# Cross-attention stage: the bank of the layer-norm transposes, the place of the projections and of the normalising pass

**Profiler page.** One profiled execution on the slowest core, in us unless ns is written; L12 is line 12 of the kernel. 1 busy time (PEld: TensorE's weight loads), 2 busy tenths in 40 slices (PEclk: granted clock), 3 DMA queues, 4 the chain that ended last, 5 costly groups with the idle time before them and its releaser, 6 DMA issues. The chain is left out here.

```text
span 3677.3 us, 56515 instructions
## 1 busy us (share of the span) xinstructions
PE 3459.3 (94%) x20624; PEld 2810.6 (76%) x20624; DVE 2278.5 (62%) x5002; ACT 1497.9 (41%) x3973; POOL 1177.4 (32%) x1036
## 2 busy tenths in 40 slices
PE   5999995999999969999999969999999699999998
PEld 4667674888888857888888858888888588888887
DVE  5787874899999974333322249999999543322231
ACT  4666663555555543111111135555555321111111
POOL 2443432555555520111111145555555011111111
PEclk7999997999999989999999989999999899999999
DMA  5022223111121123111111131112111331111111
GB/s 133 15 70 63 69 66 132 47 59 59 58 67 61 56 81 95 63 63 63 63 63 63 52 104 58 59 58 76 58 59 51 94 130 55 58 57 57 58 63 52
DMA packets 215591, 249.21 MB, mean 68 GB/s; under 512 B 32761, under 2 KB 142594, under 8 KB 215317
## 3 DMA queue, kind: packets, MB, share of 16 engines
q1 hardware_dynamic: 215317, 245.61, 20.6%
HBM read 138.17 MB, written 90.61 MB: 62 GB/s over the span
## 5 line engine op out<-in xcount | busy, mean ns | idle before, releaser
L1690 DVE SCALAR_TENSOR_TENSOR u_full<-banks,b_cols,gate 128x512 f32<-128x512 f32 (+1 forms) x176 | 132.1, 750 | 889.7 <-ACT gate L1632 792.9
L45 PE MATMUL banks<-fxT_h,w_h 128*128 128x512 f32 (+1 forms) x1408 | 558.8, 397 | 4.7 <-DVE fxT_l L1682 4.7
L47 PE MATMUL banks<-fxT_h,w_l 128*128 128x512 f32 (+1 forms) x1408 | 558.1, 396 | 0.0
L46 PE MATMUL banks<-fxT_l,w_h 128*128 128x512 f32 (+1 forms) x1408 | 556.8, 395 | 0.0
L1632 ACT ACTIVATE gate<-banks,b_cols 128x512 f32<-128x512 f32 (+1 forms) x176 | 121.2, 688 | 1029.0 <-PE banks L47 1029.0
L1026 POOL TENSOR_TENSOR rn<-ssq,neg_half 128x8 f32<-128x8 f32 x128 | 210.9, 1647 | 409.0 <-DVE ssq L1298 402.5
L45 PE MATMUL banks<-wqkv_h,hT_h 128*128 128x512 f32 x768 | 323.3, 421 | 16.5 <-DVE wqkv_l L1285 16.5
L1339 DVE TENSOR_SCALAR prob<-prob,rc 128x384 f32<-128x384 f32 (+2 forms) x512 | 315.6, 658 | 9.1
L45 PEld LDWEIGHTS banks<-fxT_h,w_h 128*128 128x128 f32 (+1 forms) x1408 | 260.8, 185 | 75.1 <-DVE fxT_l L1682 10.8
L1234 ACT ACTIVATE pT_h<-banks 128x384 fp32r<-128x384 f32 (+2 forms) x512 | 213.7, 469 | 255.3 <-PE banks L1123 254.2
L1545 POOL TENSOR_TENSOR f_x<-f_x,f_res 128x512 f32<-128x512 f32 x64 | 80.6, 1292 | 726.5 <-DVE f_res L1706 726.5
(11 more groups left out here) (170 smaller groups left out, 8189.0 us busy)
## 6 DMA issues: line engine op xcount, KB each, us to landing
y_in<-y_rows SPq DMA_DIRECT2D x64, 256.0 KB, 2.9
z_rows<-y_in SPq DMA_DIRECT2D x64, 256.0 KB, 2.0
f_res<-z_rows SPq DMA_DIRECT2D x16, 1024.0 KB, 5.6
f_x<-x_rows SPq DMA_DIRECT2D x16, 1024.0 KB, 8.1
y_rows<-f_res SPq DMA_DIRECT2D x16, 1024.0 KB, 4.3
out_rows<-f_x SPq DMA_DIRECT2D x16, 1024.0 KB, 4.8
w_ffn_stage<-in_w SPq DMA_DIRECT2D x30, 512.0 KB, 4.8
x_in<-in_x SPq DMA_DIRECT2D x10, 1024.0 KB, 6.7
```

The costliest lines, as they stand in the source:

```text
L45: pe.matmul(out, a_h, b_h, start=start, stop=False)
L46: pe.matmul(out, a_h, b_l, start=False, stop=False)
L47: return pe.matmul(out, a_l, b_h, start=False, stop=stop)
L1690: e.scalar_tensor_tensor(out=u_full[r, m % 2, :], in0=ps[r, 2 * (m % 2), :], scalar=b1[r, m, 0:1], in1=gate[r, :], op0=ALU.add, op1=ALU.mu ...
```

**Starting point.**

| what | value |
|---|---|
| time, median of 3 runs | 3681.16 us (3679.16 to 3682.94) |
| time of the profiled execution | 3679.16 us |
| its span | 3677.3 us |
| PE busy over the span | 3459.3 us (94%) |
| DVE busy | 2278.5 us (62%) |
| ACT busy | 1497.9 us (41%) |
| POOL busy | 1177.4 us (32%) |
| cross-attention stage, 110 to 560 us: PE / DVE / ACT busy | 415.1 / 365.9 / 289.3 us of 450 |

**Task.**

```python
# x: (2, 2048, 512) f32, ctx: (2, 154, 512) f32; 16 heads of 32
def xattn(query, key, value, Wq, bq, Wk, bk, Wv, bv, Wo, bo):
    q = (query @ Wq.T + bq).reshape(b, -1, H, HD).transpose(0, 2, 1, 3)
    k = (key @ Wk.T + bk).reshape(b, -1, H, HD).transpose(0, 2, 1, 3)
    v = (value @ Wv.T + bv).reshape(b, -1, H, HD).transpose(0, 2, 1, 3)
    scores = jnp.einsum('bhqd,bhkd->bhqk', q, k) / jnp.sqrt(jnp.float32(HD))
    attn = jax.nn.softmax(scores, axis=-1)
    out = jnp.einsum('bhqk,bhkd->bhqd', attn, v)
    return out.transpose(0, 2, 1, 3).reshape(b, -1, D) @ Wo.T + bo
x = x + xattn(_layernorm(x), ctx, ctx, Wq, bq, Wk, bk, Wv, bv, Wo, bo)
x = x + ffn(_layernorm(x), ...)      # two layers of local attention and feed-forward
```

**Change tried.**

- The transposes of xn, which shared banks 4 and 5 with the transposes of probabilities in one rotation of turns, go to bank 7 with the queries and projections. Each waits for the eviction of what stood in bank 7. Three of the four now stand behind the values of their step instead of in front of them.
- The transposes of probabilities alternate over banks 4 and 5 by themselves, so each waits for the eviction of the one two steps back.
- Projections 1 and 2 stand in front of the values of their step instead of behind them.
- VectorE's four passes that write y_t stand together at step (1, 2), instead of two there and two at step (2, 2).

```diff
--- before.py
+++ after.py
@@ -305,17 +305,6 @@
     K_LOADED, V_LOADED = 16 * 2 * QUAD, 16 * 2 * len(segments)
     LEAD = 1 + GT
     OWN_BEFORE, OWN_FIRST, OWN = 2 * LEAD + GT + 1, LEAD + NS, LEAD + NS + 2 * GT
-    X_SLOT = {(1, 3): 0, (1, 4): 1, (2, 0): 2, (2, 1): 3}
-
-    def turn(q, k, x):
-
-        return QK * q + k + sum((a, b) < (q, k) for a, b in X_SLOT) + x
-
-    def in_turn(n):
-
-        return next((QK * q + k, X_SLOT[q, k] if x else None) for q in range(DC) for k in range(QK) for x in range(2)
-                    if (not x or (q, k) in X_SLOT) and turn(q, k, x) == n)
-
     wq, wo, k_bd, v_bd, x_in, ld_x = (keep[name] for name in ("wq", "wo", "k_bd", "v_bd", "x_in", "ld_x"))
 
     with ExitStack() as st:
@@ -478,26 +467,13 @@
 
             @block.tensor
             def _(e):
-                def transpose_x(it, k, bank):
+                def transpose_x(it, k, bank, free):
 
                     e.wait_ge(dv_xn, GT * it + GT)
+                    free()
                     for tt in range(GT):
                         last = e.transpose(ps[:, bank, tt * P:(tt + 1) * P], xn[:, tt, k * P:(k + 1) * P], ident[:])
                     last.then_inc(pe_x, 1)
-
-                def bank_of_turn(it, n, last_group):
-
-                    if last_group:
-                        e.wait_ge(dv_t, max(NM * it + n - 1, 0))
-                    elif n < 2:
-                        e.wait_ge(dv_t, max(NM * it + n - 1, 0))
-                    else:
-                        m, c = in_turn(n - 2)
-                        if c is None:
-                            e.wait_ge(dv_t, NM * it + m + 1)
-                        else:
-                            e.wait_ge(dv_x, DC * (it + 1) + c + 1)
-                    return 4 + n % 2
 
                 def queries(c, free):
                     free()
@@ -521,15 +497,15 @@
                                             [x[r, c % DC, :, :].rearrange("p a s -> p (a s)") for x in k_bd], True, True)
                     last.then_inc(pe_s, 1)
 
-                def transpose_p(it, m, last_group):
+                def transpose_p(it, m):
                     c, k = divmod(m, QK)
                     if k == 0:
 
                         e.wait_ge(pl_p, NS * it + GT * (c + 1))
 
-                    bank = bank_of_turn(it, m if last_group else turn(c, k, 0), last_group)
+                    e.wait_ge(dv_t, max(NM * it + (m - 1), 0))
                     for tt in range(GT):
-                        last = e.transpose(ps[0:rows_of[k], bank, tt * P:(tt + 1) * P],
+                        last = e.transpose(ps[0:rows_of[k], 4 + m % 2, tt * P:(tt + 1) * P],
                                            prob[:, c % 2, tt, k * P:k * P + rows_of[k]], ident[:])
                     last.then_inc(pe_t, 1)
 
@@ -562,6 +538,9 @@
                     def w_out(n):
                         return lambda: e.wait_ge(dv_x1, GT * it + (n - GT))
 
+                    def x_out(n):
+                        return lambda: e.wait_ge(dv_x, DC * it + (DC + n))
+
                     def reloaded(half, loaded):
 
                         if s == 0 or g.last:
@@ -572,18 +551,21 @@
                             m = QK * q + k
                             if k < GT - 1 and not (g.last and q == DC - 1):
                                 scores(it, q + 1, k + 1)
-                            transpose_p(it, m, g.last)
-                            if (q, k) in X_SLOT and not g.last:
-                                transpose_x(it + 1, X_SLOT[q, k], bank_of_turn(it, turn(q, k, 1), False))
+                            transpose_p(it, m)
                             if (q, k) == (0, 1):
                                 queries(2, q_out(2))
+                            elif (q, k) == (0, 3) and not g.first:
+                                project(1, TURNS, w_out(1))
+                            elif (q, k) == (0, 4) and not g.first:
+                                project(2, TURNS, w_out(2))
                             elif (q, k) == (1, 0) and not g.first:
                                 project(3, TURNS, w_out(3))
                             elif (q, k) == (1, 2):
                                 queries(3, q_out(3) if g.first else w_out(4))
+                            elif (q, k) == (2, 1) and not g.last:
+                                transpose_x(it + 1, 3, TURNS, x_out(3))
                             elif (q, k) == (2, 2) and not g.last:
-                                e.wait_ge(dv_x, DC * it + 2 * DC)
-                                queries(0, q_out(4))
+                                queries(0, x_out(4))
                             elif (q, k) == (3, 2) and not g.last:
                                 queries(1, q_out(5))
                             if k == 0 and not (g.first and q == 0):
@@ -603,14 +585,18 @@
                             if (q, k) == (0, 2) and not g.first:
                                 e.wait_ge(dv_o, DC * it)
                                 project(0, TURNS, q_out(3))
-                            elif (q, k) in ((0, 3), (0, 4)) and not g.first:
-                                project(k - 2, TURNS, w_out(k - 2))
+                            elif (q, k) == (1, 3) and not g.last:
+                                transpose_x(it + 1, 0, TURNS, q_out(4))
+                            elif (q, k) == (1, 4) and not g.last:
+                                transpose_x(it + 1, 1, TURNS, x_out(1))
+                            elif (q, k) == (2, 0) and not g.last:
+                                transpose_x(it + 1, 2, TURNS, x_out(2))
 
                 def nothing():
                     pass
 
                 for k in range(DC):
-                    transpose_x(0, k, k)
+                    transpose_x(0, k, k, nothing)
                 queries(0, lambda: e.wait_ge(dv_x, DC))
                 for half in ld_k:
                     e.wait_ge(half, K_LOADED)
@@ -648,10 +634,10 @@
                                            bias=nmx[:, n, r:r + 1], scale=SCALE, accum_out=sm[:, n, r:r + 1])
                     ins.then_inc(ac_exp, 1)
 
-                def hi_p(it, m, bank):
+                def hi_p(it, m):
                     k = m % QK
                     e.wait_ge(pe_t, NM * it + m + 1)
-                    e.activation(pT[0][0:rows_of[k], k, :], ps[0:rows_of[k], bank, :], ACT.Copy).then_inc(ac_t, 1)
+                    e.activation(pT[0][0:rows_of[k], k, :], ps[0:rows_of[k], 4 + m % 2, :], ACT.Copy).then_inc(ac_t, 1)
 
                 def hi_o(it, c):
 
@@ -667,9 +653,10 @@
                                 hi_o(it, q - 1)
                             if k == (2 if q == 0 else 3) and (q < 2 or not g.last):
                                 hi_q(it, q + 2)
-                            hi_p(it, QK * q + k, 4 + (QK * q + k if g.last else turn(q, k, 0)) % 2)
-                            if (q, k) in X_SLOT and not g.last:
-                                hi_x(it + 1, X_SLOT[q, k], 4 + turn(q, k, 1) % 2)
+                            hi_p(it, QK * q + k)
+                            x_of = {(1, 3): 0, (1, 4): 1, (2, 0): 2, (2, 1): 3}.get((q, k))
+                            if x_of is not None and not g.last:
+                                hi_x(it + 1, x_of, TURNS)
                             if k < GT - 1 and more:
                                 exps(it, q + 1, k + 1)
                             if k == GT and not (g.last and q >= DC - 2):
@@ -741,10 +728,10 @@
                     e.wait_ge(ac_exp, NS * it + (GT * c + tt + 1))
                     e.reciprocal(rc[:, n, :], sm[:, n, :]).then_inc(dv_rc, 1)
 
-                def lo_p(it, m, bank):
+                def lo_p(it, m):
                     k = m % QK
                     e.wait_ge(ac_t, NM * it + m + 1)
-                    e.tensor_tensor(pT[1][0:rows_of[k], k, :], ps[0:rows_of[k], bank, :],
+                    e.tensor_tensor(pT[1][0:rows_of[k], k, :], ps[0:rows_of[k], 4 + m % 2, :],
                                     pT[0][0:rows_of[k], k, :].bitcast(F32), ALU.subtract).then_inc(dv_t, 1)
 
                 def lo_o(it, c):
@@ -793,17 +781,17 @@
                                 lo_o(it, q - 1)
                             if k < GT and more:
                                 recip(it, q + 1, k)
-                            lo_p(it, QK * q + k, 4 + (QK * q + k if g.last else turn(q, k, 0)) % 2)
-                            if (q, k) in X_SLOT and not g.last:
-                                lo_x(it + 1, X_SLOT[q, k], 4 + turn(q, k, 1) % 2)
+                            lo_p(it, QK * q + k)
+                            if x_of is not None and not g.last:
+                                lo_x(it + 1, x_of, TURNS)
                             if k == GT and not (g.last and q >= DC - 2):
                                 maxima(it, q + 2, 0)
                             if (q, k) in ((0, 1), (0, 2)) and not g.last:
                                 normalise(it + 1, g.slot(1), (0, 1) if k == 1 else (2, 3))
```

(4 more changed lines are left out.)

**Effect.** Change in run time: +0.82%.

The changed kernel takes 3710.88 us (median of 6 runs, 3706.96 to 3716.14) against 3680.59 us for the kernel before (median of 6). The ratio is 1.0082, with a 95% interval of 1.0068 to 1.0094: 30 us slower. The profiled execution took 3710.49 us, with a span of 3708.7 us.

What follows compares the result with a forecast made beforehand. The cross-attention stage (110 to 560 us) was taken as TensorE's work plus its waits. Added waits of about 2 us in each of six groups, less slack given back, made +10 us: 3691 us, range 3674 to 3706.

Steps and rivals of the forecast that it cites:

- The expected +10 us: Whole kernel: about +2 us in each of six groups, less some slack that later waits on exponentials give back.
- the term of the projections: Project 1, directly behind a 0.6 us transpose, waits for x_in's addition (0.69 us): +0.4 us a group.
- later waits on exponentials: Cross-attention stage: slack in these TensorE waits gives back some of the added time, leaving +10 us in all.
- the 2 us a group: Cross-attention stage: sum of the added TensorE waits, about +2 us in each of six groups.
- The wait at bank 7: First xn transpose waits for VectorE's xqT_l behind four y_t passes: about 2.4 us in place of 1.10, +1.3.
- The other two waits of a group: TensorE's waits of 0.46 and 1.18 us mostly stay, as xn's last transpose and the next queries need xT_l.
- The scores that wait for exponentials: xn's transposes behind the values hold ScalarE, whose exponentials start later and delay the scores by some 0.5 us.
- Bank and y_t together: Wait for xqT_l at bank 7, +1.3 us, and scores delayed by late exponentials, some 0.5 us, in each group.

**Why the prediction had the right direction and a third of the size.**

The largest cause of the 30 us, and nearly half of them, is the new place of the output projections: a group has four of them, project 0 to 3, and TensorE now waits 0.41 us in front of project 1 and 1.50 us in front of project 3 until VectorE has added the projection ahead of it to x_in. The projections add 2.03 us to a group of 512 rows (67.94 us with bank and projections changed, against 65.91 us with the bank alone). Seven groups have them, which makes 14 us, and the kernel before with nothing but the projections moved took 3699.81 us against 3683.5 us. Moving the transposes of xn, the next group's normalised rows, to bank 7 adds 1.04 us a group (65.91 against 64.87). Putting VectorE's four y_t passes, which normalise the group before, in one place adds 0.69 us (68.63 against 67.94). The three make up the 3.76 us that a group grew.

**The expected +10 us, against 30 measured.** The step that failed is the term of the projections: it was put at 0.4 us a group, and they cost 2.03. The prediction counted project 1, which stands right behind a short transpose and waits for VectorE to add project 0 to x_in. That wait was 0.41 us. It missed project 3, which waits 1.50 us for the addition of project 2. It also counted six groups where the projections have seven, and expected later waits on exponentials to give some of the 2 us a group back. With the projections alone moved, those waits were 10.6 us in all from 100 to 600 us, as in the kernel before, so they gave nothing back. Here are TensorE's scores (L45) and transpose, then VectorE's rows, from the changed kernel:

```profile
221.22 0.41 PE L45 MATMUL banks<-k_bd_h,xqT_h 64*128 64x308 f32 x2
...
222.26 0.66 PE L508 MATMUL banks<-ident,x_prob 128*128 128x128 f32 x4
...
218.47 0.69 DVE L734 TENSOR_TENSOR xpT_l<-banks,xpT_h 104x512 fp32r<-104x512 f32 x1 [1.06 <-ACT xpT_h L640]
221.97 0.80 DVE L721 TENSOR_REDUCE x_mx<-banks 128x4 f32<-128x616 f32 x1 [2.80 <-PE banks L47]
222.80 0.17 DVE L724 TENSOR_SCALAR x_nmx<-x_mx 128x4 f32<-128x4 f32 x1
222.88 0.69 DVE L750 BATCH_NORM_STATS2 y_stats<-x_in 128x6 f32<-128x512 f32 x1
223.60 0.18 DVE L752 BATCH_NORM_AGGREGATE y_mv<-y_stats 128x2 f32<-128x6 f32 x1
223.70 0.66 DVE L746 TENSOR_TENSOR x_in<-banks,x_in 128x512 f32<-128x512 f32 x1
```

In VectorE's program the maxima (L721) of the next scores stand in front of the addition to x_in (L746) of project 2. With project 2 in front of the values and the scores, TensorE makes those scores (221.22) only behind it. VectorE idles 2.80 us at the maxima; then come the maxima, their scaling, two passes of statistics of the row tile before (L750, L752), and the addition at 223.70, though project 2 had been done since about 220.6 (its last matmul started at 220.20 and took 0.39 us). TensorE has just a transpose to do meanwhile, and project 3 starts at 224.41. With project 2 alone put back behind the scores, the maxima were made during project 2, this wait was gone, a group took 1.36 us less, and the kernel took 3698.47 us. The Trainium skill, page "Perfetto Trace Analysis", section "Tensor Engine Instruction", says that VectorE takes its queue strictly in order. By that rule an addition whose input is ready still stands behind maxima whose input isn't, and the trace agrees: the 2.80 us are spent in front of the maxima, and for the last 1.4 us of them project 2 was already done.

**The wait at bank 7, counted as 2.4 us in place of 1.10.** The mechanism was right: the first xn transpose waits until VectorE has evicted the queries (xqT_l) from bank 7, and the y_t passes stand in front of that eviction. The wait was 1.65 us. With two y_t passes it was 0.95 us behind the values of the step and 1.64 us in front of them, so it is the place behind the values, and not the bank, that kept it below the 1.10 us of before. The size was too large because the prediction doubled the 1.54 us that a pair of y_t passes takes. VectorE's timeline of the changed kernel, once for the first pass and once for all four, and GpSimd's beside it:

```profile
234.30 1.08 DVE L762 TENSOR_SCALAR y_t<-x_in,y_mv,y_rs 128x512 f32<-128x512 f32 x1
...
234.30 2.45 DVE L762 TENSOR_SCALAR y_t<-x_in,y_mv,y_rs 128x512 f32<-128x512 f32 x4
...
233.89 1.21 POOL L438 TENSOR_TENSOR x_prob<-x_prob,x_rc 128x616 f32<-128x616 f32 x1
```

The first pass took 1.08 us and all four took 2.45 us, so the other three cost (2.45 - 1.08) / 3 = 0.46 us each. The two added ones are worth 0.91 us, not 1.54. About 0.2 us of that was slack, since with two passes VectorE still had to wait for the high part of the queries (in the kernel with the bank alone y_t ended at 167.55 us and xqT_l started at 167.68). GpSimd's division of x_prob was running until 235.10 us, and only the first pass overlapped it. The Trainium skill, page "SBUF — State Buffer", section "Who interferes with whom", says that a tensor_scalar between tensors in SBUF can take the port pair that VectorE shares with GpSimd, and that whoever comes second is blocked. The traces agree: the pass that overlapped the division by 0.80 us took 1.08 us, and each later one 0.46 us more. In the kernel before, a pass that overlapped a division by 0.58 us (from 564.81 to 565.39) took 0.85 us, and four passes with no division beside them took 1.92 us:

```profile
564.81 0.85 DVE L775 TENSOR_SCALAR y_t<-x_in,y_mv,y_rs 128x512 f32<-128x512 f32 x1
...
593.39 1.92 DVE L775 TENSOR_SCALAR y_t<-x_in,y_mv,y_rs 128x512 f32<-128x512 f32 x4 [1.12 <-POOL y_rs L443]
```

No run removed the division, so the traces show that the long pass goes with the overlap, and not that the port is the reason.

**The other two waits of a group, 0.46 and 1.18 us in front of transposes of probabilities, were expected to stay, and did.** They are 0.61 and 1.18 us after the change, now at xn's last transpose and at the next queries, both for xT_l. The transposes of probabilities no longer wait (0.4 us in all against 18.7 us in the window of 100 to 600 us), but TensorE waits as long at the next instructions.

**The scores that wait for exponentials, estimated to come 0.5 us late, waited 0.89 us.** The prediction put it down to ScalarE, whose exponentials stand behind its evictions of the xn transposes. The trace of the kernel with the bank alone changed puts it on VectorE: its maxima stand behind xT_l, and xn was transposed behind the scores, so the maxima began 1.8 us after the scores were made, while ScalarE stood idle for 1.67 us. With the transposes in front again this wait went, the one for xqT_l grew from 0.95 to 1.64 us, and the group took nearly the same time (65.80 us against 65.91).

**The direction was right, and the size of the other two parts met by luck.** Bank and y_t together were counted at 1.8 us a group (1.3 at bank 7 and 0.5 for the exponentials), and they measured 1.73 us (1.04 and 0.69). But the wait at bank 7 grew by only 0.55 us, and the exponentials and the next wait took the place of the rest (0.89 us, and 0.15 more in front of the last xn transpose). The direction didn't need this luck, as each of the three parts was a loss.

**The clock was left out.** In the profiled execution of the changed kernel TensorE's granted clock fell in two groups, which took 2.0 and 1.8 us longer than the others. The prediction had no term for it. The sum by undisturbed groups is 14.2 us (2.03 in seven groups, projections) + 6.2 us (1.04 in six, bank) + 4.1 us (0.69 in six, y_t) = 24.5 us. With the 3.8 us of the two long groups that makes 28.3 of the 28.9 us by which the stretch from the first projection 0 to the last one grew in the profiled executions (141.44 to 577.38 us before, 141.11 to 605.95 us after). No run held the clock fixed, so its part in the medians is argued and not shown, and 2.5 us of the 31.4 us that the span grew lie outside this stretch and stay open.

**What to carry to other kernels.**

When an instruction is moved on one engine, look at what the engine that must serve it does in its own order in between: an eviction that stands behind a wait for later work of the mover costs the whole way round. Moving a producer ahead can cost more than it gains while its consumer's program stays as it was; here it cost 2.03 us a group. No run moved VectorE's maxima behind its addition, so what the projections in their new place would then give is open. When one wait on a shared buffer is loosened, check whether the next one down the chain ends at nearly the same time; here two waits of 0.46 and 1.18 us changed their name and stayed.

**What the runs showed of the hardware.**

The granted clock fell in one execution and not in another at the same place of a group and with the same waits. Here is the kernel with the projections alone moved, TensorE's timeline and two slices of 5 us, in which the busy times of PE, PEld, DVE, ACT and POOL come first and the clock stands behind them:

```profile
175.87 0.66 PE L532 MATMUL banks<-ident,x_prob 128*128 128x128 f32 x4 [0.46 <-DVE xpT_l L749]
...
178.98 1.11 PE L532 MATMUL banks<-ident,x_prob 128*128 128x128 f32 x4 [1.17 <-DVE xpT_l L749]
...
180.32 0.63 PE L46 MATMUL banks<-xT_l,wq_h 128*128 128x512 f32 x1
...
175.00:180.00 5.00, 3.37 (x25) 2.45 (x23) 4.63 (x9) 5.00 (x21) 3.91 (x4) 0.87 0.00 0
180.00:185.00 5.00, 5.00 (x21) 4.02 (x21) 3.35 (x7) 2.87 (x10) 2.09 (x2) 0.79 0.17 19
```

The kernel before, at the same point of its group:

```profile
173.65 0.66 PE L532 MATMUL banks<-ident,x_prob 128*128 128x128 f32 x4 [0.47 <-DVE xpT_l L747]
...
176.76 0.66 PE L532 MATMUL banks<-ident,x_prob 128*128 128x128 f32 x4 [1.18 <-DVE xpT_l L747]
...
177.69 0.40 PE L46 MATMUL banks<-xT_l,wq_h 128*128 128x512 f32 x1
...
172.00:182.00 10.00, 8.36 (x49) 6.10 (x48) 8.62 (x17) 8.96 (x35) 6.12 (x5) 1.00 0.01 2
```

The waits in front of the transposes are the same (0.46 and 1.17 us against 0.47 and 1.18), and so is the order of TensorE's work ahead of them from project 3 on. In the first kernel the matmul shown behind them took 0.63 us instead of 0.40, with the clock at 0.87 and then 0.79 as means of slices that hold both levels, 2.4 and 1.2 GHz; in the second it stayed at 1.00. The Trainium skill, page "TensorE: Matmul & The Clock Gate", section "What's actually happening", says that the clock follows how busy TensorE has been. The traces agree so far that the falls came behind stretches with waits; that the same waits sometimes don't lower it is also seen here. How often it fell doesn't go by the waits either: of six groups in each profiled execution none was hit in the kernel before, two in the changed kernel, and all six with the projections moved alone, which waits less than the changed kernel. There is one such execution of each kernel. What decides it stays open.
